# A one-hot compared with a row in PSUM, transposes in transpose mode, and a stored sum of encoded edge and update

## What was changed

Three parts. (1) The one-hot's constant row 0 to 127 is copied once per loop into PSUM and read from there; in s0 and s1 the second bank of `psw` that held it was the second buffer of the expansion `pexp`, which now has one. (2) The transposes of `Gs`, and of the update in s0, are matmuls in transpose mode. (3) g1 stores the encoded edge already scaled by its norm's gain, s0 stores the sum of that and the scaled update (VectorE, one stage later than ScalarE's copy was), and s1 loads one tensor where it loaded two and multiplies it by one matrix. The load of `z` has four buffers instead of two. Semaphores are shared by all loops and counted on, which the cut below leaves out.

```diff
-        iow8 = ...
-        def onehot(eng, P, j):
-            return eng.tensor_tensor(P[:, :, :], iow8,
+        def onehot(eng, P, columns, j):
+            return eng.tensor_tensor(P[:, :, :], bc(columns.rearrange("p (o e) -> p o e", o=1), [128, G, 128]),
...
+                columns = psw[:, 512:640] if expand else ps[4][:, 0:128]
+                L_DONE = L_SUM + 1 if mlp and zout is not None and not attr else L_ST
...
-                    zt = [many(f"z{n}", [16 if attr else 128, 512]) for n in range(NZ)]
+                    summed = zout is not None and not attr
+                    DZ = 4
+                    zt = many("z", [16 if attr else 128, 512], n=DZ)
...
-                    pexp = [ps[4][:, :], psw[:, 512:1024]]
+                    pexp = ps[4][:, :]
...
                 def dve(eng):
+                    eng.tensor_copy(columns, iow[:, :])
+                    eng.drain()
                     def step(j, i, b):
+                        if mlp and summed and stage(j, L_SUM):
+                            k, k4 = (b - L_SUM) % 2, (b - L_SUM) % 4
+                            done(eng, p_rt, j, L_SUM)
+                            landed(eng, s_ro, 1, i, b, L_SUM + 2)
+                            eng.scalar_tensor_tensor(out=rT[k][:, :], in0=ps[5][:, :], scalar=gct[1][:, 0:1], in1=zt[k4][:, :],
+                                                     op0=ALU.mult, op1=ALU.add).then_inc(v_sum.sem, 1)
...
-                            if zout is not None:
+                            if attr:
                                 done(eng, p_rt, j, L_SEG)
                                 landed(eng, s_ro, 1, i, b, L_SEG + 2)
-                                eng.activation(rT[k][:, :], ps[5][:, :], ACT.Copy).then_inc(a_rt.sem, 1)
+                                eng.activation(rT[k][:, :], ps[5][:, :], ACT.Copy, scale=gct[0][:, 0:1]).then_inc(a_rt.sem, 1)
...
-                                               ident[:, :], start=q == 0, stop=False, skip_group_check=True)
-                            for n in range(NZ):
-                                last = eng.matmul(ps[k][:, :], (e_w0 if attr else zws[n])[:, :], zt[n][k][:, :],
-                                                  start=not expand and n == 0, stop=n == NZ - 1, skip_group_check=True)
+                                               ident[:, :], start=q == 0, stop=False, is_transpose=True, skip_group_check=True)
+                            eng.matmul(ps[k][:, :], (e_w0 if attr else zw)[:, :], zt[(b - L_PRE) % DZ][:, :],
+                                       start=not expand, stop=True, skip_group_check=True).then_inc(p_pre.sem, 1)
...
-                                        last = eng.matmul(ps[5][:, 128 * q:128 * q + 128], both, ident[:, :], start=True, stop=True)
+                                        last = eng.matmul(ps[5][:, 128 * q:128 * q + 128], both, ident[:, :],
+                                                          start=q == 0, stop=q == 3, is_transpose=True, skip_group_check=True)
...
-                            done(eng, v_add, j, L_EXP + 2)
+                            done(eng, v_add, j, L_EXP + 1)
...
-        edge_loop("s0", ..., zsrc=(z_d,), zws=(zw[0],), zout=r_d)
+        edge_loop("s0", ..., zsrc=z_d, zw=zw[0], zout=e_d)
...
-        edge_loop("s1", ..., zsrc=(z_d, r_d), zws=(zw[1], zw[2]))
+        edge_loop("s1", ..., zsrc=e_d, zw=zw[1])
```

More of the change, by code:

```diff
@@ L84, in build @@
         z_d = dram("z_d", (NIT, 128, 512))
-        r_d = dram("r_d", (NIT, 128, 512))
+        e_d = dram("e_d", (NIT, 128, 512))
         ps = [ctx.enter_context(nc.psum_tensor(f"ps{i}", [128, 512], F32)) for i in range(6)]
@@ L108, in build @@
         e_b0 = sbuf(ctx, "e_b0", [128, 1])
-        zw = [sbuf(ctx, f"zw{i}", [128, 128]) for i in range(3)]
+        zw = [sbuf(ctx, f"zw{i}", [128, 128]) for i in range(2)]
+        gct = [sbuf(ctx, f"gct{i}", [128, 1]) for i in range(2)]
         wab = [sbuf(ctx, f"wab{i}", [64, 128]) for i in range(2)]
@@ L364, in weights @@
                 w0t = [sbuf(c, f"w0t{i}", [128, 64]) for i in range(2)]
-                gct = [sbuf(c, f"gct{i}", [128, 1]) for i in range(2)]
                 bct = [sbuf(c, f"bct{i}", [64, 1]) for i in range(2)]
@@ L370, in weights @@
                 both = [sbuf(c, f"bab_f{s}", [1, 128]) for s in range(2)]
-                zt = [sbuf(c, f"zt{i}", [128, 64]) for i in range(3)]
                 SPLITS = [(e_b1[i], b1t[i], 64, 8) for i in range(3)] + [(n_b1[i], b1t[3 + i], 64, 4) for i in range(3)] + [
@@ L543, in dve @@
                         split(eng, 6 + s)
-                    for i, (g, s) in enumerate([(0, 0), (0, 1), (1, 1)]):
-                        eng.tensor_scalar(zt[i][:, :], w0t[s][:, :], gct[g][:, 0:1], None, ALU.mult)
-                        diagonal(eng, zw[i], zt[i])
+                    for s in range(2):
+                        diagonal(eng, zw[s], w0t[s])
                     degrees(eng, 12, C // DC)
@@ L592, in landed @@
             if not isinstance(gen, int) or gen >= 0:
-                eng.wait_ge(sems[(b - off) % d], (gen + 1) * (16 * n))
+                m = sems[(b - off) % d]
+                eng.wait_ge(m.sem, (gen + 1) * (16 * n) + m.base)
         def settle(eng, sem):
@@ L608, in build, with edge_loop @@
         L_IX, L_DL, L_BW, L_PT, L_EXP, L_ADD, L_Z, L_PRE, L_LN, L_SEG, L_ST = 0, 1, 2, 2, 3, 4, 4, 5, 6, 7, 8
+        L_SUM = 8
         v_p, p_seg, a_seg, a_h, p_pre, p_x, a_sq, v_ln, v_msg = [
             mark(f"e_{n}") for n in ("vp", "pseg", "aseg", "ah", "ppre", "px", "asq", "vln", "vmsg")]
-        a_pt, a_ab, p_b, v_add, p_rt, a_rt = [mark(f"e_{n}") for n in ("apt", "aab", "pb", "vadd", "prt", "art")]
+        a_pt, a_ab, p_b, v_add, p_rt, a_rt, v_sum = [mark(f"e_{n}") for n in ("apt", "aab", "pb", "vadd", "prt", "art", "vsum")]
         s_m = [ctx.enter_context(nc.semaphore(f"e_mark{b}")) for b in range(2)]
-        def edge_loop(tag, FG, table, seg_d, mlp=None, attr=False, expand=False, zsrc=(), zws=(), zout=None, ew2=None):
+        s_ix, s_z, s_so, s_ro, s_dl = [[mark(f"e_{n}{b}") for b in range(m)] for n, m in (("ix", 4), ("z", 4), ("so", 2), ("ro", 2), ("dl", 2))]
+        def edge_loop(tag, FG, table, seg_d, mlp=None, attr=False, expand=False, zsrc=None, zw=None, zout=None, ew2=None):
             L_GA = 2 if expand else 3
@@ L625, in many, with landings @@
                     return [sbuf(c, f"{tag}_{name}{b}", shape, dt) for b in range(n)]
[L627 to L631, removed]
+                def landings(name, n):
+                    return [Mark(c.enter_context(nc.semaphore(f"{tag}_{name}{b}"))) for b in range(n)]
+                columns = psw[:, 512:640] if expand else ps[4][:, 0:128]
+                L_DONE = L_SUM + 1 if mlp and zout is not None and not attr else L_ST
                 ix = many("ix", [128, G], I32, 4)
@@ L637, in edge_loop @@
                 sg = many("sg", [128, G * FS])
-                s_ix, s_g, s_so = sems("ix", 4), sems("g", 4), sems("so")
+                s_g = landings("g", 4)
                 if mlp:
@@ L641, in edge_loop @@
                     ss, vv, yy, tt, mq = [sbuf(c, f"{tag}_{n}", [128, G]) for n in ("ss", "vv", "yy", "tt", "mq")]
-                    NZ = 1 if attr else len(zsrc)
-                    zt = [many(f"z{n}", [16 if attr else 128, 512]) for n in range(NZ)]
-                    s_z = sems("z")
+                    summed = zout is not None and not attr
+                    DZ = 4
+                    zt = many("z", [16 if attr else 128, 512], n=DZ)
                 if expand:
@@ L648, in edge_loop @@
                     ab = sbuf(c, f"{tag}_ab", [128, G * 128])
-                    s_dl, s_bw = sems("dl"), sems("bw")
-                    pexp = [ps[4][:, :], psw[:, 512:1024]]
+                    s_bw = landings("bw", 2)
+                    pexp = ps[4][:, :]
                 if zout is not None:
                     rT = many("rT", [128, 512])
-                    s_ro = sems("ro")
                 def sp(eng):
@@ L660, in step @@
                             eng.dma_start(ix[b][:, :], a["src_s"][bass.ds(j, 1), :, :].rearrange("o p s -> p (o s)")
-                                          ).then_inc(s_ix[b], 16)
+                                          ).then_inc(s_ix[b].sem, 16)
                         if stage(j, L_DL) and expand:
@@ L666, in step @@
                             eng.dma_start(dl[k][:, :], dl_d[bass.ds((j - L_DL) * (G * 128), G * 128)].partition_broadcast(128)
-                                          ).then_inc(s_dl[k], 16)
+                                          ).then_inc(s_dl[k].sem, 16)
                         if stage(j, L_BW) and expand:
@@ L676, in step @@
                                 eng.dma_start(Bw[k][:, t, :], tb_f[bass.ds(at[t], 128 * 64)].rearrange("(p f) -> p f", f=64)
-                                              ).then_inc(s_bw[k], 16)
+                                              ).then_inc(s_bw[k].sem, 16)
```

(83 more changed lines are left out.)

## The program it belongs to

```python
msg = xw[r] * norm[:, None]                          # graph convolution, twice
out = jax.ops.segment_sum(msg, c, num_segments=num_nodes)
...
e = _ln(_mlp(edge_feat, edge_enc_w0, ...), edge_enc_g, edge_enc_beta)
for s in range(S):                                   # S = 2 edge and node blocks
    ce = jnp.concatenate([e, n[senders], n[receivers]], axis=-1)
    e = e + _ln(_mlp(ce, edge_blk_w0[s], ...), edge_blk_g[s], edge_blk_beta[s])
    agg = jax.ops.segment_sum(e, receivers, num_segments=num_nodes)
    n = n + _ln(_mlp(jnp.concatenate([n, agg], axis=-1), node_blk_w0[s], ...), ...)
```

## The kernel as it stood

| | us |
|---|---|
| median of 3 runs | 18910.94 (18869.26 to 18924.86) |
| profiled execution | 18932.48, its span 18930.1 |
| PE busy | 12825.2 (68%) |
| POOL (GpSimd) busy | 13507.8 (71%) |
| DVE (VectorE) busy | 7452.3 (39%) |
| ACT (ScalarE) busy | 4680.2 (25%) |

### One profiled run, no edit

How to read it: one execution, slowest core, us unless ns; L and a number is a source line. 1 busy time by engine, 2 the same in 40 slices (tenths; PEclk the granted TensorE clock), 3 DMA queues, 4 the chain that set the end, 5 groups by cost and what they waited for, 6 DMA issues and landing times. The chain is left out here.

```text
span 18930.1 us, 289560 instructions
## 1 busy us (share of the span) xinstructions
PE 12825.2 (68%) x72619; PEld 10532.7 (56%) x72619; DVE 7452.3 (39%) x22153; ACT 4680.2 (25%) x6874; POOL 13507.8 (71%) x13550
## 2 busy tenths in 40 slices
PE   0788888888233333333388888888868888888877
PEld 0566666666233333333267777777756666666665
DVE  2444444444211111111244444444444444444443
ACT  0222222222000000000034444444423333333331
POOL 2777777777577777777547777777757777777772
PEclk9766666666555555555578888888878888988885
DMA  1222222222100000000035555555535555555550
GB/s 58 57 66 67 66 66 66 66 66 71 26 13 13 13 13 13 13 13 13 12 103 151 152 151 153 152 152 152 151 79 148 150 150 152 150 150 150 150 138 13
DMA packets 2325405, 1677.24 MB, mean 89 GB/s; under 512 B 1529909, under 2 KB 1687225, under 8 KB 2323833
## 3 DMA queue, kind: packets, MB, share of 16 engines
q1 hardware_dynamic: 1874383, 1379.66, 23.9%
q0 software_dynamic: 447328, 295.69, 10.1%
q10 hardware_dynamic: 3570, 0.45, 0.0%
HBM read 1069.08 MB, written 605.00 MB: 88 GB/s over the span
## 5 line engine op out<-in xcount | busy, mean ns | idle before, releaser
L712 POOL DMA_INDIRECT s_gt<-ta_d,s_ix x6464 | 6467.1, 1000 | 2327.4 <-issue 1971.6
L824 PE MATMUL psw<-g_R,g_P 128*128 128x80 f32 (+1 forms) x12928 | 2793.5, 384 | 2672.0 <-ACT g_sg L780 2608.8
L824 PEld LDWEIGHTS psw<-g_R,g_P 128*128 128x128 f32 x12928 | 2674.5, 315 | 3168.3 <-issue 2530.8
L712 POOL DMA_INDIRECT g_gt<-xs_d,g_ix x3232 | 3247.7, 1005 | 1024.5 <-issue 985.1
L712 POOL DMA_INDIRECT g_gt<-ys_d,g_ix x3232 | 3107.2, 961 | 1044.7 <-issue 984.8
L602 DVE TENSOR_TENSOR g_P<-iow,dlT 128x1024 f32<-128x1024 f32 x808 | 994.4, 1231 | 3241.6 <-PE psw L824 3233.6
L808 PE MATMUL ps<-ident,s_Gs 128*128 128x128 f32 x6464 | 1168.3, 336 | 1423.9 <-DMA s_z<-r_d 751.2
L824 PEld LDWEIGHTS psw<-s_R,s_P 128*128 128x128 f32 x12928 | 1762.9, 211 | 554.2 <-issue 533.0
L808 PEld LDWEIGHTS ps<-ident,s_Gs 128*128 128x128 f32 x6464 | 987.7, 234 | 1651.0 <-issue 819.3
L824 PE MATMUL psw<-s_R,s_P 128*128 128x64 f32 x12928 | 1684.2, 288 | 13.5 <-issue 8.2
L780 ACT ACTIVATE g_sg<-psw 128x640 f32<-128x640 f32 (+1 forms) x808 | 396.7, 491 | 5061.2 <-DMA seg_d<-g_sg 3919.3
(11 more groups left out here) (291 smaller groups left out, 16679.0 us busy)
## 6 DMA issues: line engine op xcount, KB each, us to landing
s_dl<-dl_d SPq DMA_DIRECT2D x808, 256.0 KB
s_Bw<-tb_d SPq DMA_DIRECT2D x6464, 32.0 KB
s_z<-z_d SPq DMA_DIRECT2D x808, 256.0 KB, 3.0
seg_d<-s_sg SPq DMA_DIRECT2D x808, 256.0 KB
seg_d<-g_sg SPq DMA_DIRECT2D x404, 320.0 KB, 2.2
z_d<-g_rT SPq DMA_DIRECT2D x404, 256.0 KB
s_gt<-ta_d,s_ix POOLq DMA_INDIRECT x6464
r_d<-s_rT SPq DMA_DIRECT2D x404, 256.0 KB
```

Of the source, the lines that this page charges most:

```text
L712: eng.indirect_dma_start(out=gt[k][:, s, :], out_offset=None, in_=table[:, :], in_offset=bass.IndirectOffsetOnAxis(ap=ix[k][:, s:s + 1], a ...
L824: last = eng.matmul(psw[:, SP_ * t:SP_ * t + FS], P[k][:, s, :], R[k][:, s, :], start=True, stop=True)
```

## Forecast, written ahead of the run

The prediction took GpSimd's row of gathers to bound all four edge loops: 18,911 us less 602 us of gather excess is 18,309; some 15 us for the longer tail and leftover collisions make 18,325 us, range 18,270 to 18,480.

## Timing with the edit

New time over old: 0.9685, so faster.

| | before | after |
|---|---|---|
| median, us (8 runs each) | 18919.71 | 18320.91 (18306.32 to 18347.28) |
| span of the profiled execution, us | 18930.1 | 18313.1 |
| POOL busy, us | 13507.8 | 12925.5 |
| DVE busy, us | 7452.3 | 7789.2 |
| PE busy, us | 12825.2 | 12576.5 |

The ratio is 0.9685, with a 95% interval of 0.9674 to 0.9696: 599 us less by the medians, 617 us less between the two profiled spans.

What follows compares the result with a forecast made beforehand.

Steps and rivals of the forecast that it cites:

- GpSimd's gathers set the pace of all four edge loops: All four edge loops: back-to-back gathers bound them, taking about 17,200 of 18,911 us, with idle before them almost all issue.
- A gather that meets the one-hot stands until its end: VectorE's one-hot, both operands in SBUF: a gather starting in it took 2.00 us, against 0.95 with the update's scaling.
- The excess over 945 ns is the gain: Gathers of all edge loops: a one-hot row in PSUM removes 356 + 194 + 52 = 602 us, all on the path.
- The term for g2: Second graph convolution: 3232 gathers, mean 961 ns, each lose 16 ns of excess, 52 us in all.
- The 15 us put in for leftovers: Whole kernel: some 15 us added to the forecast for the longer tail and leftover collisions.
- The other parts lie off the path: Last loop's dropped load and matmul, shorter transposes and VectorE's added sum: none lies on the path that sets the end.
- where 0.7 was put: VectorE's added sum, replacing ScalarE's copy: about 0.7 us per tile against a period of 10.
- the single PSUM bank for the expansion would keep up: Expansion buffer: one bank ties TensorE closer to the gathers, but with less work it should keep up.
- TensorE's clock could fall so far that TensorE sets the pace: TensorE: granted clock could fall to 0.5 with less work, making the time about 19,000 us; chance of slower 0.05.
- The 700 us of that rival: Last loop: TensorE's 2822 us at clock 0.89, less a sixth, become about 4190 at 0.5, some 700 us over the window.

## Review

### Why the prediction was right

It said 18,325 us, in a range of 18,270 to 18,480; measured was 18,321 us. That the two lie 4 us apart is in part luck: the gathers gave back 21 us less than was added up, and 36 us that the sum did not have came from outside them.

The main cause is that VectorE's one-hot (the comparison of the edges' destinations with the row 0 to 127) no longer holds up GpSimd's gathers. While a comparison with both operands in SBUF ran, a gather that started could not get on until it was over; with one operand in PSUM it can. Shown: with only the row moved to PSUM the kernel before took 18,327.6 us, and with only the row moved back to SBUF the changed kernel took 18,951.4 us, against 18,962.4 for the kernel before, measured beside them. The 1203 gathers that started well inside a one-hot took 1422 ns in the mean before, 573 us in all above 945 ns each; in the kernel after 1157 gathers did so and took 945 ns.

- *GpSimd's gathers set the pace of all four edge loops, because the idle time before them is almost all issue.* Right. From the first gather of a loop to the end of its last it took 4233, 4092, 4195 and 4244 us in the four loops before (the two graph convolutions, g1 and g2, and the two edge blocks, s0 and s1), and 4042, 4058, 4042 and 4041 us after, 581 us less in all, with no gap over 0.32 us in between. After, that is 10.0 us per tile, eight times 0.945 us plus 0.305 us of issue.
- *A gather that meets the one-hot stands until its end, while one that meets the scaling of the update (one operand in PSUM) does not.* Right. It was read from two pairs in the timeline, and the whole trace before bears it out: none of the 1203 gathers that started well inside a one-hot took less than 977 ns, while all but 7 of the 1204 that started in a VectorE scaling or addition with one operand in PSUM took 965 ns or less. With the row back in SBUF two stretched gathers took 1.47 and 1.62 us and ended 0.81 us after the one-hot; with the row in PSUM a gather 0.10 us into a one-hot took 0.94 us. With the row in SBUF but the destinations in PSUM it was 0.94 us too and 18,329.7 us in all, so it takes both operands in SBUF to stop a gather. The Trainium skill says the same in "SBUF — State Buffer", section "Who interferes with whom": a VectorE instruction with two SBUF inputs contends with a GpSimd instruction that reads SBUF. The trace agrees, 2.00 us against 0.94. A remark there, that `tensor_tensor` (the one-hot's instruction) was not seen to stall DMA issued from GpSimd, does not carry over to these indirect gathers.
- *The excess over 945 ns is the gain: 356 + 194 + 52 = 602 us.* Nearly right: the gathers gave back 355.5 + 190.9 + 34.3 = 580.7 us. The term for g2 was 18 us too large, since its gathers stayed at 951 ns, not 945: there the multiply of messages and edge weights (0.29 us, both operands in SBUF) still holds gathers, one of which took 1.00 us. The 387 gathers that start within that multiply hold 17.7 us of the 18.7 that g2's gathers still take above 945 ns each, and before it was 17.7 us too: the sum counted them with the one-hot's. The 15 us put in for leftovers cover most of that. Of the 617 us between the profiled spans, another 30 are a shorter wait for the first indices of s0 and s1 (355.8 us before, 325.8 after). That wait was 341.9 us with the row back in SBUF, 354.4 with the row in PSUM alone and 368.6 with the destinations in PSUM, without a pattern, so its cause stays open.
- *The other parts lie off the path.* Right. With both of them but the row in SBUF the ratio to the kernel before was 0.9987 (0.9964 to 1.001). The added sum takes 0.75 us per tile of s0, where 0.7 was put, and VectorE was busy there for 1770 of 3000 us, against 1580 at the same pace without it (the kernel before with only the row moved to PSUM); no gather waited for it. That the single PSUM bank for the expansion would keep up was right too: that same kernel, with TensorE's old work, kept GpSimd's pace of 2403 and 2404 gathers in 3000 us.
- *TensorE's clock could fall so far that TensorE sets the pace (about 19,000 us).* It fell, but not so far. In the loops of the edge blocks, s0 and s1, it went from 0.89 and 0.90 to 0.78 and 0.77, means between its levels of 1.2 GHz (0.50) and 2.4 GHz (1.00). TensorE was then busy for 2578 and 2514 of 3000 us, and the pace stayed GpSimd's. The 700 us of that rival were worked out for s1 alone, while the clock fell in both loops.

### What to carry to other kernels

Where GpSimd issues gathers back to back, look at the mean of one against its most common duration (1000 against 947 ns in the edge blocks here): a few per cent of excess can be one gather per tile that stands behind a VectorE instruction with both operands in SBUF, and the timeline shows which instruction. Move the operand that never changes into PSUM, once ahead of the loop: no instruction was added to the loop, the one-hot took as long as before, and with that alone the time fell by 3.2%. Work taken off an engine that does not set the pace bought nothing here, so test the parts of such a change one by one.

### What the runs showed of the hardware that was not expected

A gather is held only if it starts while the VectorE instruction runs. In the kernel before, the 211 gathers that started up to 0.1 us ahead of a one-hot took 946 ns in the mean, and the 51 that started in its first 0.03 us took 945; all 1203 that started from 0.05 us after its start to 0.15 us before its end were held. In g2 many gathers started just ahead of the one-hot, and their mean was 961 ns where the other loops had 1000 and 1005.

With less work TensorE got a lower clock and was busy as long as before. In 3000 us of s1 (the second edge block), at the same pace, the kernel before with only the row moved to PSUM ran 15,910 matmul instructions in 2536 us of busy time at a clock of 0.91; the full change ran 14,105 in 2514 us at 0.77. In s0 (the first) it was 17,710 in 2580 us at 0.90 against 15,291 in 2578 us at 0.78. A matmul that neither kernel changed, the sum of the edges by destination in s1, took 276 ns in the one and 326 in the other. The clock went with the other parts of the change (transposes, stored sum, single load), and not with the row or the gathers' pace: with only the row back in SBUF it was 0.78 and 0.76, at the old pace. These are the windows of that kernel in s0 and s1: window, length, busy us and count of PE, PEld, DVE, ACT and POOL, then PE clock, DMA share and GB/s.

```profile
10000.00:13000.00 3000.00, 2510.60 (x14764) 2122.48 (x14762) 1685.46 (x4925) 1099.59 (x1449) 2293.28 (x2319) 0.78 0.57 152
15000.00:18000.00 3000.00, 2416.18 (x13392) 2021.13 (x13390) 1468.94 (x4560) 1081.35 (x1425) 2305.26 (x2280) 0.76 0.50 125
```

Whether the transposes in transpose mode, the matmul that s1 no longer does, or both brought the clock down was not separated; in s0, where no matmul was dropped, the transposes are the only part of TensorE's work that changed. Nor do the runs tell whether it was the smaller amount of work or the transposes' mode itself.
